# A token mixer's recurrence on TensorE and VectorE: where the stride of the spread operands lies, read-outs of half blocks, and fewer joining products

## The diff under test

The source of a fill is read with time innermost (eight neighbours in a row) and the bank is written with the step at a distance of 64 elements and the column at 2; before, it was read with the column innermost, 64 elements apart, and written at a stride of 2. Reads of the outputs are done by half blocks, each half in a bank of its own, and the order of fills is interleaved with them. After the last step the state is scaled once by the decay, and one set of products ("locals") gives what every piece hands on by itself; a carry is then one product for each batch. The last half block is summed on VectorE. The mean of the outputs is taken off by the centering matrix in the products themselves, in place of a copy and further products. The sums of the bonus move to the stage of the inputs. A table for the locals is loaded over the spread table during the last block.

```diff
             for b in ALL_B:
+                need(pe, ("rk", b))
+                product(2 + b, "ones", kept["rk"][:, b, :], every, "pe_rk", b)
...
+            for b in ALL_B:
+                need(act, ("pe_rk", b))
+                done(act.copy(kept["rk"][:, b, :], banks[2 + b][:, :]), "rk_sum", b)
...
-FIRST_FEED = 3
+FIRST_FEED = 1
+READ_STEPS = SCAN_STEPS // 2
+def fill_order():
+    order = [(0, f) for f in SCAN_FILLS] + [(1, f) for f in SCAN_FILLS[0:4]]
+    for p in range(SCAN_BLOCKS):
+        order += [(p + 1, f) for f in SCAN_WIDE] if p + 1 < SCAN_BLOCKS else [(SCAN_BLOCKS, "last")]
+        order += [(p + 2, f) for f in SCAN_FILLS[0:4]] if p + 2 < SCAN_BLOCKS else []
+    return order
...
         def columns(flat):
-            return flat.rearrange("p (c t) -> p t c", t=PIECE)
+            return flat.rearrange("p (c t) -> p c t", t=PIECE)
...
-                    source = by_time[f[:-1]][:, p * SCAN_STEPS:(p + 1) * SCAN_STEPS, :]
-                    to = in_pairs(bank)
+                    source = by_time[f[:-1]][:, :, p * SCAN_STEPS:(p + 1) * SCAN_STEPS]
+                    to = in_pairs(bank).rearrange("p s c j -> p c s j")
                     for n in range(2):
                         last = pe.matmul(to[:, :, :, n], spread[:, 2 * int(f[-1]) + n, :], source, start=True, stop=True)
...
-            def read(p):
-                need(pe, ("seen", p, SCAN_STEPS - 1) if p < SCAN_BLOCKS else ("last_seen",))
-                if p > 1:
-                    need(pe, ("read_out", p - 2))
+            def read(p, half):
+                need(pe, ("seen", p, half * READ_STEPS + READ_STEPS - 1))
+                if p:
+                    need(pe, ("read_out", p - 1, half))
+                elif half:
+                    need(pe, ("last_w_wide",))
+                first = 1 + p % 2 * SCAN_STEPS + half * READ_STEPS
                 for j in range(HS):
-                    last = pe.matmul(banks[6 + p % 2][:, 0:many * 2 * SCAN_COLS].rearrange("p (s f c) -> p s f c", s=many, f=2),
-                                     ident[:, :], seen[:, 1 + first:1 + first + many, :, :, j],
-                                     start=j == 0, stop=j == HS - 1)
+                    last = pe.matmul(banks[6 + half][:, 0:READ_STEPS * 2 * SCAN_COLS].rearrange(
+                        "p (s f c) -> p s f c", s=READ_STEPS, f=2), ident[:, :],
+                        seen[:, first:first + READ_STEPS, :, :, j], start=j == 0, stop=j == HS - 1)
...
             def carry(c):
-                need(pe, ("wide_n", c))
+                need(pe, ("wide_m", c), ("entry", c), ("wide", SCAN_BLOCKS - 1, "b3"))
                 for b in ALL_B:
-                    at = slice(b * HS, (b + 1) * HS)
-                    last = pe.matmul(carried(c)[:, at], wide_n(c)[:, b, :], vec["pick"], start=True, stop=c == 0)
-                    if c:
-                        need(pe, ("wide_m", c), ("entry", c))
-                        last = pe.matmul(carried(c)[:, at], wide_m(c)[:, b, :], entry[:, c, b, :], start=False, stop=True)
+                    last = pe.matmul(carried(c)[:, b, :], wide_m(c)[:, b, :], entering(c)[:, b, :], start=True, stop=True)
...
-                done(pe.matmul(banks[b][:, :], ident[:, :], y_own[:, b, :], start=True, stop=False), "own", b)
+                need(pe, ("y_tail",), ("y_last",), ("read_out", SCAN_BLOCKS - 1, 0))
+                done(pe.matmul(banks[b][:, :], center[:, :], y_own[:, b, :], start=True, stop=False), "own", b)
...
             for p in range(SCAN_BLOCKS):
+                for f in SCAN_WIDE if p + 1 < SCAN_BLOCKS else ("last",):
+                    fill(p + 1, f)
+                read(p, 0)
+                if p + 2 < SCAN_BLOCKS:
+                    for f in SCAN_FILLS[0:4]:
+                        fill(p + 2, f)
                 if p + 1 < SCAN_BLOCKS:
-                    for f in SCAN_FILLS:
-                        fill(p + 1, f)
-                else:
-                    fill(SCAN_BLOCKS, "last")
-                read(p)
+                    read(p, 1)
+            for j in range(HS):
+                last = pe.matmul(banks[7][:, 0:SCAN_COLS * HS], gather[:, j, :],
+                                 items[:, j, :, :].rearrange("p c i -> p (c i)"), start=j == 0, stop=j == HS - 1)
+            done(last, "locals")
...
-                need(pe, ("y_out", b))
-                done(pe.matmul(banks[4 + b][:, :], center[:, :], y[:, b, :], start=True, stop=True), "pe_centered", b)
...
-                done(act.copy(y[:, b, :], banks[b][:, :]), "y_out", b)
...
+            for b in ALL_B:
+                done(dve.tensor_tensor(in_pieces(bonus[:, b, :]), in_pieces(bonus[:, b, :]), v_of(b), ALU.mult),
+                     "bonus", b)
...
+            done(dve.tensor_reduce(yz_at[:, tail:PIECE - 1, :, :], seen[:, 1 + ring - READ_STEPS:1 + ring, :, :, :],
+                                   AX.X, ALU.add), "y_tail")
+            done(dve.tensor_reduce(yz_at[:, PIECE - 1, :, :], seen[:, 1, :, :, :], AX.X, ALU.add), "y_last")
```

More of the change, by code:

```diff
@@ L1238, in mixer @@
         mixer_inputs(nc, shared, ins, mats, vecs, mat, vec, kept)
-        mixer_scan(nc, shared, mat, vec, kept)
+        mixer_scan(nc, shared, ins, mat, vec, kept)
 ALL_B = range(BATCH)
@@ L1255 @@
     + [(n, b) for n in ("ln_sig", "ln_ss", "guess", "guess_sq", "exp_wmk") for b in ALL_B]
-    + [(n, b) for b in ALL_B for n in ("w_exp", "w_inv")],
+    + [(n, b) for b in ALL_B for n in ("w_exp", "w_inv")] + [("rk_sum", b) for b in ALL_B],
     "dve": [("consts",)] + [(n, b) + t for n, b in (
@@ L1672 @@
 SCAN_WIDE = SCAN_FILLS[4:]
-FIRST_FEED = 3
+FIRST_FEED = 1
[6 more added lines that the diff above has]
+    return order
 def scan_order():
-    pe = [("fill", 0, f) for f in SCAN_FILLS]
-    act = [("wide", 0, f) for f in SCAN_WIDE]
-    dve = [("start",)] + [("fed", 0, i) for i in range(4)]
+    pe = [("fill", 0, f) for f in SCAN_FILLS] + [("pe_last_w",)] + [("fill", 1, f) for f in SCAN_FILLS[0:4]]
+    act = [("wide", 0, f) for f in SCAN_WIDE] + [("last_w_wide",)]
+    dve = [("start",)] + [("bonus", b) for b in ALL_B] + [("fed", 0, i) for i in range(4)]
     for p in range(SCAN_BLOCKS):
+        wide = SCAN_WIDE if p + 1 < SCAN_BLOCKS else ("last",)
+        pe += [("fill", p + 1, f) for f in wide] + [("read", p, 0)]
+        act += [("wide", p + 1, f) for f in wide] + [("read_out", p, 0)]
         if p + 1 < SCAN_BLOCKS:
-            pe += [("fill", p + 1, f) for f in SCAN_FILLS]
-            act += [("wide", p + 1, f) for f in SCAN_WIDE]
-        else:
[L1686 to L1689, removed]
+            pe += ([("fill", p + 2, f) for f in SCAN_FILLS[0:4]] if p + 2 < SCAN_BLOCKS else []) + [("read", p, 1)]
+            act += [("read_out", p, 1)]
         for s in range(SCAN_STEPS):
@@ L1694, in scan_order @@
             dve += [("u", p, s), ("v_added", p, s), ("rank_one", p, s), ("state", p, s)]
-    pe += [("carry", 0), ("read", SCAN_BLOCKS), ("pe_rk", 0), ("pe_rk", 1), ("carry", 1), ("own", 0),
-           ("carry", 2), ("own", 1), ("own", 2), ("carry", 3), ("own", 3), ("cross", 1), ("carry", 4),
-           ("cross", 2), ("cross", 3), ("pe_rk", 2), ("carry", 5), ("cross", 4), ("pe_rk", 3), ("carry", 6),
+    pe += [("locals",), ("carry", 1), ("own", 0), ("carry", 2), ("own", 1), ("own", 2), ("carry", 3), ("own", 3),
+           ("cross", 1), ("carry", 4), ("cross", 2), ("carry", 5), ("cross", 3), ("carry", 6), ("cross", 4),
            ("cross", 5), ("cross", 6), ("cross", 7)]
[L1699 to L1708, removed]
+    pe += [(n, b) for n in ("pe_var", "pe_out") for b in ALL_B]
+    act += [("entry", 1)] + [(n, b) for n in ("y_sq", "var_ln", "guess", "guess_sq") for b in ALL_B]
+    dve += [("last_seen",), ("last_state",), ("items",), ("y_tail",), ("y_last",), ("wide_m", 1), ("wide_m", 2)]
+    for c in range(1, PIECES):
+        dve += [("entry", c)] if c > 1 else []
+        dve += [("sum", c), ("centered", c), ("wide_s", c)]
+        dve += [("wide_m", c + 2)] if c + 2 < PIECES - 1 else []
     for b in ALL_B:
@@ L1713, in scan_order, with mixer_scan @@
     return {"pe": pe, "act": act, "dve": dve}
-def mixer_scan(nc, shared, mat, vec, kept):
+def mixer_scan(nc, shared, ins, mat, vec, kept):
     with ExitStack() as ctx:
@@ L1735, in mixer_scan @@
         update = seen[:, 0, :, :, :]
-        entry = sb("entry", [P, PIECES, BATCH, HS])
+        wl_wide = sb("wl_wide", [P, SCAN_COLS, HS])
+        local = sb("local", [P, BATCH, PIECES, HS])
+        entry = sb("entry", [P, BATCH, PIECES, HS])
+        row_sum = sb("row_sum", [P, PIECES, BATCH])
+        centered = sb("centered", [P, PIECES, BATCH, HS])
         center = sb("center", [P, P])
@@ L1743, in columns @@
         def columns(flat):
-            return flat.rearrange("p (c t) -> p t c", t=PIECE)
+            return flat.rearrange("p (c t) -> p c t", t=PIECE)
         by_time = {n: columns(kept[n].rearrange("p b s -> p (b s)")) for n in ("kk", "b", "k")}
```

(183 more changed lines are left out.)

6 lines of the change are left out of this document (2 added, 4 removed).

## What the kernel has to compute

```python
def step(s, inp):
    q_, w_, k_, v_, a_, b_ = inp
    sa = jnp.einsum('bhij,bhj->bhi', s, a_)
    s = s * w_[:, :, None, :] + sa[..., None] * b_[:, :, None, :] + v_[..., None] * k_[:, :, None, :]
    return (s, jnp.einsum('bhij,bhj->bhi', s, q_))
_, y = jax.lax.scan(step, s0, (qt, wt, kt, vt, at, bt))
yg = y.reshape(Bx, Tx, H, HS)
mu = yg.mean(-1, keepdims=True)
var = ((yg - mu) ** 2).mean(-1, keepdims=True)
y = ((yg - mu) / jnp.sqrt(var + EPS)).reshape(Bx, Tx, C) * ln_w + ln_b
rk = (r.reshape(Bx, Tx, H, HS) * k.reshape(Bx, Tx, H, HS) * time_faaaa.reshape(H, HS)).sum(-1, keepdims=True)
y = y + (rk * v.reshape(Bx, Tx, H, HS)).reshape(Bx, Tx, C)
return y * g @ Wo.T
```

## Where the time went without the edit

| | |
|---|---|
| time, median of 3 runs | 4202.36 us (4202.3 to 4204.1) |
| time of the profiled execution | 4212.52 us |
| its span | 4210.7 us |
| TensorE busy, whole span | 3899.1 us (93%) |
| VectorE busy | 3241.7 us (77%) |
| ScalarE busy | 2462.3 us (58%) |
| mean granted TensorE clock | 0.956 |

### Profiler output for the unedited kernel

The page is one execution under the profiler, slowest core; times in us unless marked ns, Lnnn a source line. Parts: engine busy times, 40 slices in busy tenths (PEclk is TensorE's granted clock), DMA queues, the critical chain, the costliest instruction groups (busy, mean ns, idle before and its releaser), DMA issues. The chain is left out here.

```text
span 4210.7 us, 159569 instructions
## 1 busy us (share of the span) xinstructions
PE 3899.1 (93%) x63152; PEld 2406.8 (57%) x63152; DVE 3241.7 (77%) x11549; ACT 2462.3 (58%) x4385; POOL 2262.6 (54%) x2174
## 2 busy tenths in 40 slices
PE   4699999999999999987599969999999999999997
PEld 2356666666666666652234436666666666666664
DVE  3488888887888888854677658888888788888884
ACT  1257676766676767663312136676767676767674
POOL 1166666666666666643000026666666666666662
PEclk8699999999999999997799969999999999999998
DMA  1032232322322322210000013233233232332221
GB/s 36 26 86 66 74 79 64 78 75 65 85 66 75 80 67 72 72 43 14 0 0 0 0 48 77 63 77 78 68 80 78 64 85 65 79 77 64 74 64 42
DMA packets 170432, 253.55 MB, mean 60 GB/s; under 512 B 36560, under 2 KB 67664, under 8 KB 169552
## 3 DMA queue, kind: packets, MB, share of 16 engines
q1 hardware_dynamic: 169680, 243.21, 22.5%
HBM read 37.55 MB, written 1.05 MB: 9 GB/s over the span
## 5 line engine op out<-in xcount | busy, mean ns | idle before, releaser
L506 PE MATMUL stack_proj<-stack_w_qkv,stack_xs 128*128 128x512 f32 x2304 | 1193.9, 614 | 71.3 <-POOL stack_xs L1137 45.7
L1145 POOL TENSOR_TENSOR stack_roped<-stack_rot_c,stack_rot_s 128x512 f32<-128x512 f32 x768 | 973.6, 1276 | 354.3 <-DVE stack_rot_s L968 353.7
L1155 POOL TENSOR_TENSOR stack_roped<-stack_roped,stack_rnorm 128x512 f32<-128x512 f32 x768 | 812.6, 1069 | 197.9 <-DVE stack_rnorm L1000 197.9
L1163 POOL TENSOR_TENSOR stack_s_m<-stack_s_m,stack_smax 128x512 f32<-128x512 f32 x384 | 402.4, 1048 | 593.9 <-DVE stack_smax L1011 593.8
L966 DVE TENSOR_TENSOR stack_rot_c<-stack_proj,rot_tables 128x512 f32<-128x512 f32 x768 | 528.2, 688 | 232.2 <-PE stack_proj L506 226.9
L1011 DVE CUSTOM_DVE_ANT_0 stack_s_m<-stack_bank_s,band 128x64 f32<-128x64 f32 x3072 | 476.0, 221 | 155.4 <-PE stack_bank_s L529 148.1
L506 PEld LDWEIGHTS stack_proj<-stack_w_qkv,stack_xs 128*128 128x128 f32 x2304 | 369.5, 192 | 308.4 <-issue 141.6
L977 DVE TENSOR_REDUCE stack_ssq<-stack_sq 128x8 f32<-128x512 f32 x768 | 521.0, 679 | 19.3 <-issue 4.6
L805 ACT ACTIVATE stack_sq<-stack_proj 128x512 f32<-128x512 f32 x768 | 461.2, 601 | 111.3 <-DVE stack_rot_s L968 110.7
L968 DVE TENSOR_TENSOR stack_rot_s<-stack_proj,rot_tables 128x512 f32<-128x512 f32 x768 | 522.6, 680 | 0.0
L514 PEld LDWEIGHTS stack_turn<-ident,stack_roped 128*128 128x128 f32 x3072 | 363.9, 142 | 225.5 <-issue 205.1
(11 more groups left out here) (247 smaller groups left out, 5416.3 us busy)
## 6 DMA issues: line engine op xcount, KB each, us to landing
stack_v_w<-stack_v_nat SPq DMA_DIRECT2D x1152, 130.0 KB
stack_v_w<-stack_v_nat SPq DMA_DIRECT2D x768, 65.0 KB
stack_w_qkv<-table_ffn_qkv SPq DMA_DIRECT2D x192, 96.0 KB, 2.3
stack_w_o<-table_ffn_wo SPq DMA_DIRECT2D x12, 512.0 KB, 4.1
stack_w<-table_ffn_w SPq DMA_DIRECT2D x12, 384.0 KB, 3.4
stack_w<-table_ffn_w SPq DMA_DIRECT2D x12, 192.0 KB, 3.1
x_outer<-L_attn_a_X SPq DMA_DIRECT2D x4, 256.0 KB, 3.7
ret_xpos<-table_xpos SPq DMA_DIRECT2D x1, 1024.0 KB, 5.2
```

Of the source, the lines that this page charges most:

```text
L506: pe.matmul(bank[:, :], xs[:, T, :], w_qkv[:, g.half, col:col + 512], start=True, stop=True).then_inc(done["proj_" + c], 1)
L1145: pool.tensor_tensor(roped[:, i, T % 2, :], rot_c[:, i % 2, :], rot_s[:, i % 2, :], ALU.add).then_inc(done["roped_" + c], 1)
L1155: pool.tensor_tensor(r, r, rnorm[:, T % 2, i, :].unsqueeze(2).broadcast_to([P, 8, HD]), ALU.mult).then_inc(done["united_" + c], 1)
```

## A guess before measuring

The prediction took TensorE to bound the recurrence, and VectorE its blocks after the change. Savings of 78 us (recurrence), 10 (first fills) and 22 (end) made 110 us, so 4094 us, range 4080 to 4178.

## Measured

New time over old: 0.9756, so faster.

| | before | after |
|---|---|---|
| median time | 4203.23 us (4 runs) | 4101.47 us (4 runs) |
| ratio, 95% interval | | 0.9756 [0.9739, 0.9773] |
| span of the profiled execution | 4210.7 us | 4099.7 us |
| first fills (first fill to first step) | 21.8 us | 14.2 us |
| recurrence (first step to the end of the last) | 324.5 us | 248.1 us |

The kernel became 101.8 us faster by the medians (95 to 110 us by the interval). The three stages of the two traces differ by 7.6 + 76.4 + 24.6 = 108.6 us and the spans by 111.0. The stages of before run from 2040.0 over 2061.8 and 2386.3 to 2468.5 us, which the earlier trace rows show in round microseconds.

A forecast was written before the change was run, and what follows sets the result against it.

The forecast's parts named there:

- TensorE bounded the recurrence, not VectorE: In the recurrence before, TensorE is the limit: busy 308.01 of 324 us, against 241.47 for VectorE, which carries the state.
- Some 43 us of TensorE's work in a block, against a measured block of about 40.5: Per eight-step block before: 64 fill records at 4 x 7.08 us plus 16 read-out records at 14.87, about 43 us.
- A far read, not a far write, doubles a fill: In fills, strided reads roughly double a column's cost; with neighbouring reads a record falls from 0.44 to about 0.22 us.
- With a block's TensorE work at 29 us, below VectorE's 31, the recurrence falls to about 246 us: In the recurrence, TensorE's 14 + 15 us a block drops below VectorE's some 31 us, saving 78 us.
- Half-block read-outs let the next fills start earlier: In the recurrence's blocks, reading outputs by halves lets following fills begin sooner, while the read-outs' cost stays; no separate size.
- First fills: 10 us less: The fills ahead of the first step, 22 us before, lose 10 us.
- The four bonus products on VectorE: Ahead of the first step, these products were to hide under the first fills; no separate size given.
- The end: 22 us less: After the last step, 84 us before: VectorE sums replace the 14.87 us read-out, joining products halve, copy and centering go.
- The sum: 110 us, 4094 us: Whole kernel: the savings of recurrence, first fills and end together make 110 us, giving 4094 us.

## Looking back

### Why the prediction was right, and where a step of it missed

The main cause of the 102 us is that the fills (TensorE's products that spread k, kk, r and b, its largest work in the recurrence) read neighbours instead of elements 64 apart, and that their new order let VectorE use this: the recurrence went from 324.5 to 248.1 us, 76.4 of the 108.6 us by which the mixer's stages differ in the two traces. With the fills' old access put back into the changed kernel it took 318.2 us and the kernel 4179.6 us, 0.992 of the kernel before.

**TensorE bounded the recurrence, not VectorE.** Right. VectorE was busy 241 us in the recurrence before and after; TensorE was busy 308 of 324 us before and 220 of 248 after.

**Some 43 us of TensorE's work in a block, against a measured block of about 40.5.** The work can't exceed the block, and both figures were a little off. The 40.5 us are the recurrence divided by eight, but its last block has no fills; a block with fills took 42.4 us in the kernel before (read-out to read-out). The durations of records overlap a little; from start to start the work is 4 x 6.9 + 14.7 = 42.3 us. So TensorE had no slack at all in such a block.

**A far read, not a far write, doubles a fill.** Right. A record of 256 columns lasts 379 ns with near reads and 610 ns with far reads, the near read whether it was written 64 elements apart or side by side, the far read whether at a stride of 2 or side by side. The records start 0.22 and 0.43 us apart. The Trainium skill's page "SBUF — State Buffer", section "Door 1: The DMA port swizzle (why `[64,N]` ≈ `[32,N]`)", says that SBUF has lines of 16 bytes and wants at least two accesses to each. By that rule float32 reads 64 elements apart pay and reads of neighbours don't, and the traces agree: 0.43 against 0.22 us a record. The same paragraph of the Trainium skill says that any non-contiguous PSUM access pattern significantly slows down matmuls; for the writes of these float32 products the traces disagree, with 0.22 us a record both 64 elements apart and side by side, and the measurement decides.

**With a block's TensorE work at 29 us, below VectorE's 31, the recurrence falls to about 246 us.** The number held (248.1 us), but the argument missed a condition: it compared sums of work. The fills' new access alone, put into the kernel before, brings the same sum under VectorE's, yet the recurrence took 289.0 us and the kernel 4163.9 us, 0.989 of the kernel before. There the k fills of a block stood behind the whole read-out, VectorE waited for them, and the banks came free late in turn. After a stretch in which TensorE was busy 2.24 of 7.20 us its granted clock stood at 0.50 (1.2 GHz) for the next twelve records, which took 5.3 us, about 2.7 more than at the full clock, and this came in each of six blocks: about 16 us. The new order is worth 289.0 - 248.1 = 40.9 us with cheap fills, and 324.5 - 318.2 = 6.3 us with dear ones. So the two parts, 35.5 and 6.3 us alone, give 76.4 together. That the forecast came so near was in part luck: the sum had no term for the order, and the change happened to bring the order that the sum needed.

**Half-block read-outs let the next fills start earlier.** As a source of gain this step failed: it gave nothing. With the read-outs made whole again and put behind the next k fills, the recurrence took 248.3 us and the kernel 0.973 of the kernel before, and VectorE waited for no other engine between 2062 and 2290 us. So the gain of the order lies in what this run kept: k is filled a block ahead, ahead of the read-out, and multiplied by v from the second step of a block on instead of from the fourth. No run parts the place of the k fills from that of these products.

**First fills: 10 us less.** Mis-sized: 7.6 us. The first 6.5 of the 14.2 us run at a granted clock of 0.50 to 0.59, where sixteen near-reading records took 6.54 us, hardly less than the 7.25 of far-reading ones before:

```profile
2039.99 7.25 PE L1810 MATMUL scan_bank<-mix_kept_k,mix_spread 128*128 128x256 f32 x16 [33.09 <-PEq L1278]
...
2038.32 6.54 PE L1836 MATMUL scan_bank<-mix_kept_k,mix_spread 128*128 128x256 f32 x16 [6.30 <-PEq L1278]
```

The first line is of the kernel before, the second of the changed one. The four bonus products on VectorE did hide there: it was busy 7.0 of the 14.2 us.

**The end: 22 us less.** Right, 24.6 us. The size lies in the joining (36.7 to 18.0 us) more than in the closing read-out, which I had named first and which gave 1.7 us. Of the 18.7 us in the joining, 6.4 were the sums of the bonus, moved to the stage of the inputs, and 2.5 the read-out of the last step, now summed on VectorE. What is left, some 10 us, is the carries with 48 records for 104, at a higher granted clock (0.85 for 0.71); no run changed these parts one by one, so what each gives by itself is not shown.

**The sum: 110 us, 4094 us.** The stages of the traces give 108.6 us, the medians 101.8. The parts missed by 1.6, 2.4 and 2.6 us, the last the other way, so that two of them nearly cancel; and 110 us off 4202.4 is 4092, not 4094. The 7 us between traces and medians lie within the kernels' own spread: the kernel before had medians of 4203.2, 4212.1 and 4207.9 us on different occasions, and its traced execution took 4212.5 us, the changed kernel's 4101.5. The mixer's first work comes at 1905.2 to 1915.4 us in the seven traces, behind layers that no run changed, and latest in that of the kernel before. No run places the 7 us more closely.

### What to carry to other kernels

Where TensorE rearranges data by products with a constant matrix, try the stride on the write into PSUM and keep the read of the moving operand in runs of neighbours; here, in float32 with runs of eight, this halved the product (0.43 to 0.22 us a record) for nothing in return, since copies out of the bank kept their time too (641 ns before, 629 after). Compare sums of engine work only to learn what can be reached: whether it is reached depends on what stands ahead of what in the queue, so look in the timeline for the operand that the slower engine needs first, and for the buffer that is released last. A cheaper instruction and a better order can be worth more together than the sum of each alone (here 76.4 us against 35.5 and 6.3); test them apart and together before either is dropped.

### What the runs showed of the hardware that I had not expected

- A far read doesn't slow down with TensorE's clock. In the kernel before, the first sixteen far-reading fill records took 7.25 us at a mean granted clock of 0.59, and later ones at 1.00 took 7.08. Near-reading records take 0.44 us at 0.50 (5.3 us for twelve) and 0.22 at 1.00. So what limits a far read here isn't TensorE's clock, and a near read showed its gain only at the full one.
- The engines that read the bank took no longer for reading it at a distance. With the two products of a fill in halves of the bank and time innermost, ScalarE's copies out of it took 629 ns at the median and VectorE's products of k and v 683 ns, the same as with pairs side by side.
- Short idle stretches of TensorE are not always free: with the fills' new access alone, 5.0 us of waiting in a block were followed by a stretch at a granted clock of 0.50 that cost another 2.7 us, and so in each of six blocks. The changed kernel, with 2.27 us of idle in the block shown, kept 1.00 over that whole block, and 0.95 over the recurrence.
